# One common order for the last two attention slots and the first six feed-forward tiles

**Trace summary.** How to read it: one execution, slowest core, us unless ns; L and a number is a source line. 1 busy time by engine, 2 the same in 40 slices (tenths; PEclk the granted TensorE clock), 3 DMA queues, 4 the chain that set the end, 5 groups by cost and what they waited for, 6 DMA issues and landing times.

```text
span 796.4 us, 16820 instructions
## 1 busy us (share of the span) xinstructions
PE 726.9 (91%) x5323; PEld 518.6 (65%) x5345; DVE 623.0 (78%) x1894; ACT 413.5 (52%) x657; POOL 580.4 (73%) x766
## 2 busy tenths in 40 slices
PE   2488899999999999999999998787699999999994
PEld 2477688888878878878888876554244444444441
DVE  4654878978888888888888786656799999999982
ACT  5434666577577567567568444432344444434440
POOL 5435686797788788788788756534588888888885
PEclk9687999999999999999999997899799999999997
DMA  7677876967986887876985676921257566656765
GB/s 228 174 188 182 199 166 174 239 182 202 231 202 184 219 198 198 219 197 192 219 206 158 163 184 163 256 84 60 58 123 150 144 154 143 135 142 146 154 135 160
DMA packets 137918, 137.57 MB, mean 173 GB/s; under 512 B 90317, under 2 KB 99815, under 8 KB 137703
## 3 DMA queue, kind: packets, MB, share of 16 engines
q1 hardware_dynamic: 136768, 135.97, 68.3%
q10 hardware_dynamic: 1063, 0.54, 0.4%
HBM read 40.24 MB, written 25.31 MB: 82 GB/s over the span
## 4 chain that ended last, share of the span: by engine, by line
PE 65%; issue 9%; POOL 9%; DVE 6%; DMA 6%; ACT 2%; ACTq 0%; POOLq 0%; SPq 0%; DVEq 0%
PE psum L1193 11%; PE psum L1051 9%; PE psum L1115 9%; PE psum L1073 8%; PE psum L1004 5%; PE psum L1089 5%; PE psum L1208 4%; DMA qs<-nmT 4%; PE psum L1002 4%; POOL up L545 3%; PE psum L1038 3%; PE psum L1061 3%; POOL y L559 2%; PE psum L1091 2%; PE psum L988 1%
## 5 line engine op out<-in xcount | busy, mean ns | idle before, releaser
L803 DVE CUSTOM_DVE_ANT_0 junk<-psum,mask 128x128 f32<-128x128 f32 (+1 forms) x512 | 153.9, 354 | 71.8 <-PE psum L1004 69.2
L1193 PE MATMUL psum<-w1q,xqb 128*128 128x512 bf16 (+1 forms) x756 | 160.6, 367 | 14.7 <-DVE gate L943 11.3
L545 POOL TENSOR_TENSOR up<-gate,up 128x512 f32<-128x512 f32 (+1 forms) x96 | 112.4, 1185 | 55.1 <-ACT gate L743 43.9
L1193 PEld LDWEIGHTS psum<-w1q,xqb 128*128 128x128 bf16 x768 | 75.8, 99 | 97.7 <-issue 19.5
L650 ACT ACTIVATE prob<-psum 128x768 f32<-128x768 f32 x128 | 103.6, 809 | 51.9 <-PE psum L1091 51.6
L748 ACT ACTIVATE up<-up,round_bias,hinv 128x1408 f32<-128x1408 f32 x32 | 50.0, 1561 | 128.1 <-DVE hinv L967 128.1
L478 POOL TENSOR_TENSOR prob<-prob 128x256 f32<-128x256 f32 x128 | 98.1, 772 | 6.8
L470 POOL TENSOR_SCALAR_AFFINE_SELECT prob<-prob 128x512 f32<-128x512 f32 x128 | 81.4, 638 | 21.7 <-ACT prob L650 19.9
L1208 PE MATMUL psum<-w2q,hqT 128*128 128x512 bf16 x342 | 81.6, 388 | 6.6 <-DMA hqT<-hq 6.1
L1051 PE MATMUL psum<-xT_hi,wq_hi 128*128 128x256 f32 x256 | 75.9, 296 | 10.0 <-POOL xT_lo L485 10.0
L1089 PE MATMUL psum<-qs,ks 98*128 98x256 f32 x256 | 71.4, 330 | 9.1 <-ACT prob L650 5.5
(11 more groups left out here) (116 smaller groups left out, 1802.6 us busy)
## 6 DMA issues: line engine op xcount, KB each, us to landing
qs<-q_hi SPq DMA_DIRECT2D x128, 128.0 KB, 4.3
ks<-k_hi SPq DMA_DIRECT2D x128, 128.0 KB, 4.5
xln<-x_dram SPq DMA_DIRECT2D x16, 512.0 KB, 5.9
qs<-q_lo SPq DMA_DIRECT2D x64, 128.0 KB, 4.2
ks<-k_lo SPq DMA_DIRECT2D x64, 128.0 KB, 3.8
x<-x_dram SPq DMA_DIRECT2D x16, 512.0 KB, 4.1
x_scratch<-x SPq DMA_DIRECT2D x16, 512.0 KB, 3.5
x1b<-x_scratch SPq DMA_DIRECT2D x32, 256.0 KB, 3.4
```

Source lines behind the costliest of these rows:

```text
L545: pool.tensor_tensor(up[:, t % 3, o], gate[:, t % 3, o], up[:, t % 3, o], ALU.mult).then_inc(f["prod_done"], 1)
L803: dve.tensor_tensor_reduce(junk[:, n % 2, 0:w], psum[:, h % 2, cols], m, 1.0, LOWEST, ALU.add, ALU.max, mx[:, X % 2, t, h:h + 1]).then_inc ...
L1193: last = pe.matmul(psum[:, n, 0:w], xqb[:, t % 4, k, :], w1q[:, k, half * I + o:half * I + o + w], start=(k == 0), stop=(k == KH - 1))
```

**Timings so far.**

| what | value |
|---|---|
| time, median of 3 runs | 799.52 us (799.13 to 800.4) |
| the profiled execution's own time | 798.16 us |
| its span in the trace | 796.4 us |
| PE busy | 726.9 us (91%) |
| DVE busy | 623.0 us (78%) |
| POOL busy | 580.4 us (73%) |
| ACT busy | 413.5 us (52%) |

**Computes.**

```python
B, S, H = 16, 256, 512          # 16 batches of 256 tokens; NH = 16 heads of 32; I = 1408; ctx width 128

def xattn(q, latent_kv, Wq, Wkv_expand, Wout):
    qp = q @ Wq.T
    k, v = jnp.split(latent_kv @ Wkv_expand.T, 2, axis=-1)
    qh, kh, vh = (a.reshape(b, -1, NH, HD).transpose(0, 2, 1, 3) for a in (qp, k, v))
    scores = jnp.einsum('bhqd,bhkd->bhqk', qh, kh) / jnp.sqrt(HD)
    scores = jnp.where(causal, scores, jnp.finfo(scores.dtype).min)
    out = jnp.einsum('bhqk,bhkd->bhqd', softmax(scores), vh)
    return out.transpose(0, 2, 1, 3).reshape(b, sq, H) @ Wout.T

def ffn(x, w_gate_up, w_down):                 # quantised to 127 steps along the last axis
    gate_up = jnp.einsum('bsh,oh->bso', quant_dequant(x), quant_dequant(w_gate_up))
    h = silu(gate_up[..., :I]) * gate_up[..., I:]
    return jnp.einsum('bsi,oi->bso', quant_dequant(h), quant_dequant(w_down))

x = x + tanh(g_xattn[0]) * xattn(layernorm(x), ctx_512, Wq, Wkv_expand, Wout)
x = x + tanh(g_ffn[0]) * ffn(layernorm(x), w_gate_up, w_down)
```

**Patch.** The last two attention slots (14 and 15), the remaining parts of the attention behind them and the tiles 0 to 5 become one function `ending()` on every engine, with an instruction order of its own; the loop of slots ends at 13 and the loop of tiles begins at 6. In the ending the gate and up products of tiles 0 to 2 stand between the score pairs of the last batch (PE), each product names its own PSUM bank and its own wait, the conversions of VectorE go in an order fitted to it, and the SiLU of tile 0 stands behind the last exponential (ScalarE). The down products of tiles 0 to 2 stand inside tile 5. The queries and keys of both parities now lie in one buffer `heads`, ordered by parity first, and the buffers of tiles 0 and 1 lie over the heads of the even batches, which batch 14 is the last to use. The loads of the weights and of their steps are three separate entries of the DMA list, each with the waits that its own space needs. The table of weight steps is transposed and stored one slot earlier. The order within a slot up to 13 and within a tile from 6 on stays as it was.

```diff
 
 
         scored = ExitStack()
-        qs = place(scored)("qs", [P, 2, NHEAD, S], F32R)
-        ks = place(scored)("ks", [P, 2, NHEAD, S], F32R)
+        heads = place(scored)("heads", [P, 2, 2, NHEAD, S], F32R)
+        qs, ks = heads[:, :, 0], heads[:, :, 1]
         scored.close()
-        gate = keep("gate", [P, 3, I], F32)
-        up = keep("up", [P, 3, I], F32)
...
+        STARTED = 6
         FIRST = -3
 
         def work_bank(pe, X, what, t):
 
             at = [w[:2] for w in WORK].index((what, t))
             slot = X - WORK[at][2]
+            if slot >= B - 2:
+                return BANK[what, t]
             while slot >= FIRST:
                 at -= 1
...
-        def run(slot, last, tile):
-            for b in range(FIRST, B):
+        def run(slot, ending, tile):
+            for b in range(FIRST, B - 2):
                 slot(b)
-            last()
-            for t in range(NT + 4):
+            ending()
+            for t in range(STARTED, NT + 4):
                 tile(t)
-                if t < 3:
-                    slot(B + t)
...
+                def load_w1():
+                    sp.wait_ge(s["q_done"], 2 * B)
+                    sp.wait_ge(s["w_stored"], DMA * PIECES)
+                    sp.dma_start_transpose(w1q[:], w1_scratch).then_inc(f["w1_loaded"], DMA)
+                def load_w2():
+                    sp.wait_ge(s["t_done"], 2 * B)
+                    sp.wait_ge(s["q_done"], 2 * B)
+                    wait_moved(sp, q_moved, B - 1)
+                    sp.dma_start_transpose(w2q[:], w2_scratch).then_inc(f["w2_loaded"], DMA)
+                def load_steps():
                     wait_moved(sp, q_moved, B - 1)
                     wait_moved(sp, k_moved, B - 1)
-                    sp.wait_ge(s["v_done"], 2 * B)
-                    sp.wait_ge(s["w_stored"], DMA * PIECES)
-                    sp.dma_start_transpose(w1q[:], w1_scratch).then_inc(f["w1_loaded"], DMA)
-                    for tile in range(2):
-                        load_x(tile)
-                    sp.dma_start_transpose(w2q[:], w2_scratch).then_inc(f["w2_loaded"], DMA)
                     sp.wait_ge(s["steps_stored"], DMA)
                     rows = step_scratch.rearrange("n p -> (n p)").rearrange("(a c) -> a c", a=1)
...
+                def ending():
+                    load_w1()
+                    load_x(0)
+                    load_x(1)
+                    load_residual(B - 3)
+                    store_xq(B - 5)
+                    load_steps()
+                    store_x1(B - 3)
+                    store_xq(B - 4)
+                    load_x(2)
+                    load_x(3)
+                    load_residual(B - 2)
+                    load_x1(0)
+                    load_w2()
+                    store_xq(B - 3)
+                    load_x(4)
+                    store_x1(B - 2)
+                    turn(0)
+                    load_x(5)
+                    load_residual(B - 1)
+                    load_x(6)
+                    turn(1)
...
+                def ending():
+                    select(B - 2, 0)
+                    select(B - 2, 1)
...
+                    select(B - 1, 5)
+                    add_blocks(B - 1, 5)
+                    select(B - 1, 6)
+                    select(B - 1, 7)
+                    add_blocks(B - 1, 6)
+                    add_blocks(B - 1, 7)
+                    product(0, 0)
+                    product(0, 1)
+                    product(0, 2)
+                    product(1, 0)
+                    product(1, 1)
+                    quantise(B - 3, 0)
+                    product(1, 2)
+                    product(2, 0)
+                    product(2, 1)
+                    product(2, 2)
+                    quantise(B - 3, 1)
+                    quantise_hidden(0)
+                    rsqrt2(B - 2)
+                    quantise_hidden(1)
+                    product(3, 0)
+                    quantise(B - 2, 0)
+                    product(3, 1)
+                    product(3, 2)
+                    quantise(B - 2, 1)
+                    quantise_hidden(2)
+                    product(4, 0)
+                    quantise_hidden(3)
+                    rsqrt2(B - 1)
+                    product(4, 1)
+                    product(4, 2)
+                    quantise(B - 1, 0)
+                    quantise(B - 1, 1)
+                    product(5, 0)
+                    product(5, 1)
+                    add_residual(0)
+                    quantise_hidden(4)
+                    product(5, 2)
+                    add_residual(1)
+                def product(t, c):
+                    if is_tile(t):
+                        o = slice(CHUNKS[c][0], CHUNKS[c][0] + CHUNKS[c][1])
+                        pool.wait_ge(f["silu_done"], 3 * t + c + 1)
...
+                    silu(0, 1)
+                    silu(0, 2)
+                    silu(1, 0)
+                    silu(1, 1)
+                    copy_u(B - 1, 2)
+                    silu(1, 2)
+                    silu(2, 0)
+                    magnify(0)
                     copy_u(B - 1, 3)
+                    silu(2, 1)
+                    silu(2, 2)
                     high_o(B - 1, 0)
                     high_o(B - 1, 1)
+                    magnify(1)
+                    silu(3, 0)
+                    norm2(B - 2, 0)
+                    silu(3, 1)
+                    norm2(B - 2, 1)
+                    silu(3, 2)
+                    magnify(2)
+                    silu(4, 0)
+                    silu(4, 1)
+                    magnify(3)
+                    silu(4, 2)
+                    norm2(B - 1, 0)
+                    norm2(B - 1, 1)
+                    silu(5, 0)
+                    silu(5, 1)
+                    magnify(4)
+                    silu(5, 2)
...
+                def ending():
+                    normalise(B - 3, 0)
+                    normalise(B - 3, 1)
...
+                    negate(B - 1)
+                    step(B - 4, 0)
+                    step(B - 4, 1)
+                    residual(B - 3, 0)
+                    residual(B - 3, 1)
+                    measure(B - 3, 0)
+                    measure(B - 3, 1)
+                    gate_part(0, 0, 0)
+                    up_part(0, 0, 6)
+                    up_part(0, 1, 1)
+                    gate_part(0, 1, 7)
+                    reciprocals(B - 2)
+                    split_reciprocals(B - 2)
+                    up_part(0, 2, 0)
+                    gate_part(0, 2, 6)
+                    normalise(B - 2, 0)
+                    gate_part(1, 0, 7)
+                    low_o(B - 2, 0)
+                    up_part(1, 0, 0)
+                    step(B - 3, 0)
+                    step(B - 3, 1)
+                    normalise(B - 2, 1)
+                    up_part(1, 1, 6)
+                    gate_part(1, 1, 7)
+                    gate_part(1, 2, 0)
+                    low_o(B - 2, 1)
+                    up_part(1, 2, 1)
+                    gate_part(2, 0, 2)
+                    up_part(2, 0, 6)
+                    gate_part(2, 1, 7)
+                    up_part(2, 1, 1)
+                    gate_part(2, 2, 6)
+                    up_part(2, 2, 0)
+                    hidden_step(0)
+                    reciprocals(B - 1)
+                    split_reciprocals(B - 1)
...
+                def ending():
+                    pe.wait_ge(s["max_done"], 2 * NHEAD * (B - 2) + 32)
+                    broadcast(B - 3, 0)
+                    pe.wait_ge(s["mt_copied"], B - 2 + 1)
+                    broadcast(B - 3, 1)
...
+                    pe.wait_ge(s["v_copied"], 2 * (B - 1) + 1)
+                    output(B - 3, 1, 0)
+                    output(B - 3, 1, 1)
+                    pe.wait_ge(s["mt_copied"], B - 1 + 1)
+                    gate_up(0, 0, 0, 0)
+                    pe.wait_ge(s["x1_done"], 2 * (B - 3) + 1)
+                    gate_up(0, 0, 1, 6)
+                    score_pair(B - 1, 0)
+                    pe.wait_ge(s["x1_done"], 2 * (B - 3) + 2)
+                    gate_up(0, 1, 0, 7)
+                    pe.wait_ge(s["max_done"], 2 * NHEAD * (B - 1) + 32)
+                    gate_up(0, 1, 1, 1)
+                    score_pair(B - 1, 1)
+                    weigh(B - 2, 3)
+                    score_pair(B - 1, 2)
+                    pe.wait_ge(f["c_done"], 1)
+                    gate_up(0, 2, 0, 6)
+                    pe.wait_ge(f["a_done"], 1)
+                    gate_up(0, 2, 1, 0)
+                    score_pair(B - 1, 3)
+                    weigh(B - 1, 0)
+                    pe.wait_ge(f["c_done"], 2)
+                    broadcast(B - 2, 0)
+                    pe.wait_ge(f["a_done"], 2)
+                    gate_up(1, 0, 0, 7)
+                    score_pair(B - 1, 4)
+                    pe.wait_ge(f["c_done"], 3)
+                    gate_up(1, 0, 1, 0)
+                    pe.wait_ge(f["a_done"], 4)
+                    gate_up(1, 1, 0, 7)
```

(224 more changed lines are left out.)

327 lines of the change are left out of this document (198 added, 129 removed).

**After the run.** Faster: a run takes 3.6% less time than it did.

The changed kernel takes 770.7 us (768.78 to 772.66, 4 runs) beside 799.57 us for the kernel before (799.13 to 800.4, 4 runs): a ratio of 0.964, 95% interval 0.9608 to 0.9672.

The account below looks back on a forecast made before the run. TensorE was taken to set the pace from tile 6 on; before that, 22.2 us idle and 10.6 us of lower clock made some 33 us winnable, of which 18 us were taken, giving 782 us, range 772 to 793.

Parts of the forecast that it names:

- What bounds the kernel: From tile 6 on TensorE sets the pace, busy 170.16 of 171 us at full clock; the change acts only before.
- How much there was to win: Between 475 and 567 us, TensorE's 22.2 us idle and 10.6 us of lower clock: some 33 us if all filled.
- How much of it is reached: Up to the third down product: VectorE's 57.3 us of work caps the gain at 31 us; 18 us taken.
- GpSimd's late start: SiLU of tile 0 follows the last exponential, so GpSimd starts its products about then, most of its 48.3 us afterwards.
- The clock: Between 475 and 567 us TensorE's granted clock of 0.80, 0.89 and 0.85 costs 10.6 us, counted in the possible gain.
- The strongest way to the other side: In the ending, in-order lists stall on late weights or moved maxima, TensorE idles, its clock falls: 803 us; slower 0.11.

**Why the gain was larger than predicted.**

The main cause of the 28.9 us is the place of the gate and up products of tiles 0 to 2: they run on TensorE, and their conversions (the scaled copies that free a PSUM bank) on VectorE, while the last attention batch waits for its exponentials and for its results, instead of behind all of it. With the first two tiles' products put behind the last score pairs the kernel took 782.1 us, 1.3% of the 3.6% given back. With the quantising steps packed behind their statistics and the old load order besides, it took 788.14 us, and with the products then put behind the rest of the attention too, 801.74 us, level with the kernel before. Of that last 1.5% about 1% is the products' place, by an estimate that takes off a gap of 3.70 us which the experiment itself brought in. The second part is that VectorE no longer stands in a round trip through GpSimd (inverse root) and ScalarE (normalising) between a batch's statistics and its quantising steps: with the steps packed behind their statistics again, and nothing else changed, the kernel took 777.58 us, 0.8%.

**What bounds the kernel: right.** The prediction had TensorE as the bound from tile 6 on and put the whole effect ahead of it. After the change TensorE is busy 170.00 of 170 us there, at a granted clock of 1.00.

**How much there was to win: right.** It counted 22.2 us of idle time and 10.6 us of lower clock between 475 and 567 us, 33 in all. Both nearly vanished: 4.0 us of idle time and 1.7 us of clock are left, 27.1 us less.

**How much of it is reached: wrong, and this is the step that failed.** The prediction worked out that VectorE's 57.3 us of work let six tiles' products and the third down product be done no earlier than 557 us, and then took "a little over half" of the 33 us, 18, for the waits that VectorE would still meet and for GpSimd's late start. That put this point at 570.6 us (588.6 less 18), 13.6 us above the floor; it came at 561.9 us, 4.9 us above it and 26.7 us earlier than before. The discount had no row behind it. These are all waits of VectorE between 500 and 567 us in the kernel after that the profile puts down to a releaser (what waited, for what, us in total, times, longest):

```profile
DVE hidden L1222 <- DMA s<-step_scratch: 2.2, 1, 2.2
DVE u L1036 <- PE psum L1318: 1.2, 2, 0.6
DVE x L971 <- PE psum L1366: 0.3, 1, 0.3
DVE hidden L1232 <- PE psum L1626: 0.2, 1, 0.2
DVE hidden L1222 <- PE psum L1626: 0.2, 1, 0.2
DVE hmax L1240 <- POOL hidden L664: 0.2, 1, 0.2
```

4.3 us in all; in the kernel before, the longest groups of the same stretch are these:

```profile
DVE am L859 <- ACT xn L642: 11.1, 3, 6.4
DVE x L779 <- PE psum L1073: 8.1, 3, 6.5
DVE o_lo L850 <- ACT o_hi L636: 4.4, 2, 3.3
DVE x L779 <- DMA x<-x_dram: 2.1, 1, 2.1
...
```

The first three groups and the residual's 2.1 us are nearly gone in the kernel after, where conversions of tiles 0 to 5 stand between. Group by group this is read from the two lists, not tried. The first group held TensorE most: VectorE waited 6.41 us for the normalised rows of batch 15, the banks stayed full, and TensorE stood 9.12 us before tile 2. The mean granted clock was 0.52 between 560 and 570 us. The timelines of VectorE and TensorE and the busy time by stretch in the kernel before:

```profile
561.66 0.69 DVE L859 TENSOR_REDUCE am<-xn 128x1 f32<-128x512 f32 x1 [6.41 <-ACT xn L642]
564.62 1.87 PE L1193 MATMUL psum<-w1q,xqb 128*128 128x512 bf16 x4 [9.12 <-DVE gate L943]
560.00:570.00 10.00, 5.16 (x13) 1.99 (x15) 8.10 (x19) 3.57 (x4) 4.55 (x7) 0.52 0.32 75
```

**GpSimd's late start: present, but not a cost.** Its first product of tile 0 begins at 521.3 us, as the prediction held, behind the last exponential (518.8 us). But it was busy 54.56 of the 67 us between 500 and 567, and VectorE waited 0.2 us for it. The prediction added up its work and didn't ask who waits for it.

**The clock: right in size; that it follows from the gaps is shown in part.** The prediction counted 10.6 us of lower clock and let it come back with the gaps; 8.9 us did. With the first two tiles' products behind the score pairs, gaps of 0.4 to 1.7 us come back before four of the pairs, and the mean granted clock between 500 and 530 us is 0.77, at a cost of 6.0 us of busy time (26.21 times 0.23); with the products between the pairs it is 1.00 there. 1.00 is 2.4 GHz, and a mean of 0.77 holds times at 1.2 GHz. The Trainium skill, "TensorE: Matmul & The Clock Gate", section "Loop structure matters more than you think", sets matmuls that stay back-to-back against a long DMA wait between every matmul, with which TensorE goes cold. The waits here are shorter and mostly ScalarE's, and the clock fell all the same. But the clock also falls to 0.93 between 475 and 500 us in the kernel after, behind a gap of 0.37 us, and with the products behind the score pairs it is 1.00 there behind the same gap: the gaps alone don't decide it.

**The strongest way to the other side: a real danger, avoided.** The prediction named a stall on late weights or maxima. In the kernel after, TensorE waits 1.43 us for the moved maxima and VectorE 2.2 us for the weight steps. With the loads in their old order, all else as changed, VectorE waits 22.49 us for the weight steps, TensorE 10.01 us for the first activations, and the kernel took 790.96 us. So the early loads are needed, but no gain of theirs by themselves is seen: with the products behind the score pairs and the steps packed, 788.3 us with the new load order and 788.14 us with the old one.

**What stays open.** The last step back, with the products behind the rest of the attention, cost 13.6 us, but a gap of 3.70 us on TensorE in it comes from a residual that was loaded late in that experiment, so the exact share of the products isn't settled. Two parts of the change were not tried by themselves. Tiles 0 and 1 lie over the even batches' heads: batch 15's score pairs read the odd heads while those tiles are written, so by the lists the products could not stand between them without it. And the weight steps are stored at 474.0 us instead of 501.6, without which their load could not go out at 495.8. Moving batch 14's quantising steps and batch 15's residual, statistics and steps back in the kernel before, on VectorE alone, gave a ratio of 0.9973 (0.9936 to 1.001), no clear gain: TensorE then waited 4.91 us for tile 2's activations, loaded behind the store of the residual that was moved. So the steps have no price of their own there. Why the clock falls to 0.93 between 475 and 500 us in the kernel after isn't known. Nor do the rows tell which engine sets the new end: between 500 and 567 us TensorE is busy 63.8 and VectorE 61.5 of 67 us.

**What to carry to other kernels.**

Where two stages meet, count the work that the second engine (here VectorE, 57.3 us) has left, and start the forecast from that floor: take off only waits that can be named in the new order, with their size. Here the end came 4.9 us above the floor, where the forecast had allowed for 13.6; that is one case. The Trainium skill, "Perfetto Trace Analysis", section "Optimization Strategy", says that in a kernel whose most-contended engine changes over time, interleaving its regimes may improve performance. Here TensorE is the busiest engine on both sides, and the room lay at the seam, where it was busy 69.8 of 92 us; interleaving there paid 3.6% with the lists of four engines and of the DMA ordered together. Work moved back on VectorE's list alone gave 0.27%, within an interval that holds zero. In an in-order list, put other work between an instruction and the answer that comes back through two more engines: packed together, each such trip cost VectorE 2.6 us.

**What the runs showed of the hardware.**

The DMA list's transposing load of the first weights holds that list for 11.5 us before the change, 12.8 us after it and 14.3 us in the run with the products behind the rest of the attention, and the next load goes out only then. With the old order of the loads in the changed kernel, the weight steps' load went out at 512.3 us instead of 495.8. A store that waits holds the list too: in the run with work moved back on VectorE alone, the load of tile 2's activations went out 0.4 us behind the store of a residual that was late, at 551.8 us, and TensorE stood 4.91 us for it.

The clock doesn't fall at every gap. It stays at 1.00 through the gaps of 1.43 and 1.21 us in the kernel after. It was lower where several gaps of 0.4 to 1.7 us followed one another (a mean of 0.77 between 500 and 530 us with the products behind the score pairs) and around the one of 9.12 us (0.52 between 560 and 570 us before the change). These runs give no rule for it.
